# Small experts' result rows: an accumulating scatter in DRAM in place of one-hot matmuls

## The chip, the cores and the metric

The kernel runs on one core of a Trainium2 chip. The core has five engines with a queue of instructions each: TensorE (PE, with its weight loads as PEld), VectorE (DVE), ScalarE (ACT), GpSimd (POOL) and SyncE (SP, which here only issues DMAs). They run side by side and order themselves by semaphores alone. The metric is the time of one execution in device microseconds.

## What is computed

Two layers, each cross-attention and then a feed-forward block, on x of 8 batches x 100 tokens x 256. Only the last block, a mixture of 64 experts, is touched. With T = 800 tokens it is, in the reference's words:

```
coef = zeros((T, 64)).at[arange(T)[:, None], topk_idx].add(topk_w)   # 8 experts of a token
g = einsum('th,ehi->tei', x, Wg)            # hidden 128 per expert
u = einsum('th,ehi->tei', x, Wu)
h = silu(g) * u * coef[:, :, None]
moe_out = einsum('tei,eih->th', h, Wd)
out = residual + moe_out + shared_expert
```

Most experts are chosen by few tokens: on the inputs of the reference 30 experts have any token at all, and 13 of these have more than 128.

## The kernel before

**Dense and small experts.** The experts that have tokens are sorted, the big ones first. A pass of the loop handles four of them: two *dense* ones, for which all 800 tokens are computed, and two *small* ones of at most 128 tokens, for which only the tokens in question are. `n_used` holds twice the number of passes; the list `fours` of 0, 4, 8, ... is compared with the larger of twice the big experts and the experts in use (L2128 to L2137), so a pass is counted for every four. There are 8 passes in this execution (the row of L2166 stands 128 times, 16 to a pass).

**High and low parts.** Every float32 product is made of three fp32r matmuls: high x high, high x low, low x high. ACT makes the high parts (a copy that rounds), POOL or DVE the low parts (a subtraction). `we`, `we_high`, `we_low` are a dense expert's weights, `ws`, `ws_high`, `ws_low` a small one's (128x768 with gate, up and down side by side), two buffers of each.

**A small expert, step by step** (k = 0, 1 in one pass). `rank_rows[k]` holds for each of the 800 tokens its place among the expert's tokens, the same on all 128 partitions. DVE compares it with the partition's number and sums token numbers (`find_rows`, L2417), which gives `row_of`, the token of each of 128 places. POOL gathers these rows from DRAM (`gather`, L2368). PE transposes them, multiplies by gate and up; ACT and DVE make the hidden rows; PE transposes them and multiplies by down (`small_down`, L2208). The result has one row to a place. To add it to the sum over experts, which PE keeps transposed in four PSUM banks (`yT_ps`), ACT and DVE split it in `os_high` and `os_low`, DVE makes the one-hot matrix `spread[k]` (L2424), and PE multiplies both parts by it (`small_spread`, L2218): 16 matmuls of 400 columns in a pass.

**Order of the work.** Each engine's list is written out by hand, at the end of `pe_experts1`, `act_experts1`, `pool_experts1` and `dve_experts1`. PE: gate and up of both dense experts, their four halves of down with the small experts' steps in between, and `small_spread` last. DVE: `find_rows`, then two reads of the expert list into registers (`value_load`), the dense hidden halves (`hidden`: L2406 multiplies by the token's weight, L2411 by up), `spread_rows` in the middle, then the small experts' steps and `small_low`. ACT: each dense half is a silu (L2277) and a high part (L2282), with `split_small` (L2287, a small expert's high weights) behind the second and the third silu. POOL: low parts of the dense experts' down weights, `gather`, low parts of the hidden halves (L2355) with those of the small experts' weights (L2360) between them, and low parts of the next gate and up weights. SP loads weights, token weights and ranks for the next pass in a list of its own; `load_small` is at its start and waits until the low part of the weights before has been made.

## Time and profile before

| what | value |
|---|---|
| median of 3 runs | 730.88 us (730.49 to 732.94) |
| the profiled execution | 732.75 us, its span 731.0 us, 1.75 us around it |
| mean granted clock of TensorE | 0.94 |
| PE, DVE, ACT, POOL busy | 87%, 54%, 55%, 33% of the span |
| the loop over experts | from 557.65 us to 720.89 us of the span, 8 passes |
| one pass | 19.68 us, but for the first |

The page of a profile gives busy shares over the whole span; the loop fills its last quarter, so what bounds it is read from views of the loop alone: a table of engines by stretch, and the timelines of single engines over one pass. In these timelines the first number is the start in the span, the second the duration. A row's bracket gives the idle time of its engine before it and what ended that. Memory is carved from a few arenas, so a dense expert's hidden rows and weights stand in these rows as `v_all`, the product of silu and token weight as `kT_all`; the line tells which it is.

### The profile page before, as it was taken

Reading aid. Unit: us, or ns where it says so; the run is one execution under the profiler, and the core shown is the slowest. Engines: PE = TensorE matmul, PEld = TensorE weight load, DVE = VectorE, ACT = ScalarE, POOL = GpSimd, SP = SyncE. Lnnn points to the kernel's source line nnn. Section 1 sums busy time; section 2 is a strip of 40 time slices with the busy share of each in tenths; the row PEclk is TensorE's granted clock in tenths of the full one; section 3 lists DMA queues with packets and bytes.
Section 4 is the critical chain, followed back from the end, with each engine's and each line's share of the span. In section 5 each row is a group of like instructions: output and inputs, shape, how many; then the busy total and the mean of one; then the engine's idle time right before and its main releaser. Section 6 shows DMA issues by size and latency. Waiting matters only on the chain.

```text
span 731.0 us, 15087 instructions
## 1 busy us (share of the span) xinstructions
PE 638.7 (87%) x4762; PEld 512.4 (70%) x4763; DVE 391.9 (54%) x1171; ACT 400.2 (55%) x952; POOL 242.0 (33%) x307
## 2 busy tenths in 40 slices
PE   3999889999751989998999999998696999999995
PEld 2877566666450888976878666665464999999995
DVE  5222467777643111118898745555774665566662
ACT  1454689989641333245667788686331555545442
POOL 5011455555218000001110000000044787787771
PEclk9999599999955999999999999999599999999999
DMA  6118000000086388403120010000106645555552
GB/s 146 46 31 270 7 2 2 2 2 2 1 263 214 121 282 264 149 32 85 32 53 1 8 42 1 1 2 1 32 14 170 180 141 159 155 144 148 144 143 67
DMA packets 66838, 65.11 MB, mean 89 GB/s; under 512 B 10424, under 2 KB 60373, under 8 KB 66662
## 3 DMA queue, kind: packets, MB, share of 16 engines
q1 hardware_dynamic: 62204, 58.06, 26.5%
q0 software_dynamic: 1824, 4.32, 2.3%
q10 hardware_dynamic: 2762, 2.11, 1.0%
q8 instruction: 28, 0.46, 0.3%
q14 instruction: 20, 0.16, 0.1%
HBM read 56.17 MB, written 8.29 MB: 88 GB/s over the span
## 4 chain that ended last, share of the span: by engine, by line
PE 69%; ACT 10%; DVE 7%; issue 5%; DMA 3%; POOL 3%; SPq 2%; DVEq 1%; POOLq 0%; ACTq 0%
ACT probs L767 4%; PE psum L1119 4%; PE psum L1106 4%; PE psum L2218 3%; PE psum L2166 3%; PE psum L2168 3%; PE psum L2167 3%; PE psum L615 3%; PE psum L629 3%; PE psum L1593 3%; PE psum L706 3%; PE psum L1615 3%; PE psum L1602 3%; DMA v_all<-in_L_ffn_W_dram 3%; PE psum L696 2%
## 5 line engine op out<-in xcount | busy, mean ns | idle before, releaser
L767 ACT ACTIVATE probs<-probs,negmax 100x361 f32<-100x361 f32 x128 | 68.9, 587 | 10.7 <-POOL probs L812 10.6
L820 DVE TENSOR_SCALAR_CACHE_REDUCE probs<-psum 100x361 f32<-100x361 f32 x128 | 60.7, 531 | 19.4 <-PE psum L696 19.4
L706 PEld LDWEIGHTS psum<-ident,probs 100*128 100x128 f32 (+1 forms) x384 | 40.4, 159 | 27.6 <-issue 20.4
L706 PE MATMUL psum<-ident,probs 100*128 100x100 f32 (+1 forms) x384 | 48.9, 266 | 11.2 <-ACT probsT L775 4.8
L1147 ACT ACTIVATE kT_all<-psum,kT_all 128x128 f32<-128x128 f32 x88 | 25.2, 369 | 51.6 <-PE psum L1106 51.6
L812 POOL TENSOR_SCALAR probs<-probs 100x722 f32<-100x722 f32 x64 | 50.5, 789 | 5.1
L2347 POOL TENSOR_TENSOR we_low<-v_all,we_high 128x512 fp32r<-128x512 f32 (+1 forms) x34 | 46.0, 1373 | 17.1 <-ACT we_high L2271 12.7
L1106 PE MATMUL psum<-kT_all,v_all 128*128 128x128 f32 x352 | 43.3, 283 | 8.5 <-DMA v_all<-in_L_ffn_W_dram 3.4
L2166 PE MATMUL psum<-xT_high,we_high 128*128 128x400 f32 x128 | 45.2, 353 | 5.5 <-DVE v_all L2411 4.1
L1106 PEld LDWEIGHTS psum<-kT_all,v_all 128*128 128x128 f32 x352 | 42.1, 198 | 11.2 <-issue 7.0
L2057 POOL TENSOR_TENSOR xT_low<-kT_all,xT_high 128x1600 fp32r<-128x1600 f32 x1 | 3.6, 3567 | 131.1 <-ACT xT_high L2034 131.1
L2167 PE MATMUL psum<-xT_low,we_high 128*128 128x400 f32 x128 | 44.7, 349 | 0.0
L2168 PE MATMUL psum<-xT_high,we_low 128*128 128x400 f32 x128 | 44.7, 349 | 0.0
L1119 PE MATMUL psum<-v_all,kT_all 128*128 128x256 f32 x176 | 39.9, 380 | 0.5 <-DMA v_all<-in_L_ffn_W_dram 0.5
L1666 ACT ACTIVATE probs<-probs,negmax 100x362 f32<-100x362 f32 x64 | 37.6, 595 | 3.3 <-DVE negmax L1713 3.3
L2355 POOL TENSOR_TENSOR h_low<-v_all,h_high 128x400 fp32r<-128x400 f32 x32 | 33.7, 1054 | 12.1 <-ACT h_high L2282 12.1
L1119 PEld LDWEIGHTS psum<-v_all,kT_all 128*128 128x128 f32 x176 | 32.6, 190 | 4.7 <-issue 0.8
L2282 ACT ACTIVATE h_high<-v_all 128x400 fp32r<-128x400 f32 x32 | 17.2, 538 | 34.0 <-DVE v_all L2411 34.0
L1713 DVE CUSTOM_DVE_ANT_0 probs<-psum,ctx_nat 100x362 f32<-100x362 f32 x64 | 31.0, 529 | 7.4 <-issue 5.3
L696 PE MATMUL psum<-kT_all,qT_all 32*100 32x361 f32 x256 | 30.1, 542 | 3.6 <-DVE probs L820 2.0
L2406 DVE TENSOR_TENSOR kT_all<-psum,kT_all 128x400 f32<-128x400 f32 x32 | 18.3, 573 | 27.8 <-ACT psum L2277 26.3
L809 POOL TENSOR_SCALAR negmax<-row_top 100x2 f32<-100x2 f32 x64 | 14.1, 221 | 53.9 <-DVE probs L820 51.4
(420 smaller groups left out, 1691.5 us busy)
## 6 DMA issues: line engine op xcount, KB each, us to landing
v_all<-in_L_ffn_W_dram SPq DMA_DIRECT2D x16, 1024.0 KB, 7.8
kT_all<-coefT_dram SPq DMA_DIRECT2D x18, 400.0 KB, 3.7
v_all<-in_L_ffn_Wg_dram SPq DMA_DIRECT2D x34, 128.0 KB, 2.2
v_all<-in_L_ffn_Wu_dram SPq DMA_DIRECT2D x34, 128.0 KB, 2.3
v_all<-in_L_ffn_Wd_dram SPq DMA_DIRECT2D x34, 128.0 KB, 2.3
ctx_nat<-in_ctx_dram SPq DMA_DIRECT2D x16, 192.0 KB, 2.5
xs_dram<-zeros SPq DMA_DIRECT2D x1, 2048.0 KB, 7.7
rank_rows<-rank_dram SPq DMA_DIRECT2D x18, 100.0 KB, 3.0
```

Source lines behind the costliest of these rows:

```text
L696: last = nc.tensor.matmul(psum[0:NQ, strip, 0:NKV], q0_all[at, r, c, b * NQ:(b + 1) * NQ], A0.kT[at, c, b * NKV:(b + 1) * NKV], start=True ...
L706: last = nc.tensor.transpose(pT_ps[0:rows[t], t, hh * NQ:(hh + 1) * NQ], probs[:, n % NPB, hh, t * P:t * P + rows[t]], ident[0:NQ, 0:NQ])
L767: last = nc.scalar.activation(row, row, ACT.Exp, bias=negmax[:, n % NPB, hh:hh + 1])
L812: nc.gpsimd.tensor_scalar(pair, pair, CLAMP, -CLAMP, ALU.min, ALU.max).then_inc(A0.clamped, 1)
L820: last = nc.vector.tensor_scalar(probs[:, n % NPB, hh, 0:NKV], psum[0:NQ, n % 2 * 2 + hh, 0:NKV], -CLAMP, None, ALU.max, ALU.max, accum_ou ...
L1106: last = nc.tensor.matmul(hid_ps[m // 4][:, m % 4, :], w1_e[p][:, c, m * P:(m + 1) * P], xsT[:, c, :], start=(c == 0), stop=(c == 1))
L1119: last = nc.tensor.matmul(ys_ps, hT[:, m, :], w2_e[p][:, m, :], start=(m == 0), stop=(m == HC - 1))
L1666: last = nc.scalar.activation(row, row, ACT.Exp, bias=negmax[:, n % NPB, hh:hh + 1], scale=-1.0, accum_out=sums[:, b % 2, 2 * s + hh:2 * s ...
L2166: nc.tensor.matmul(ps, we_high[p][:, col], xT_high[:, c, tok], start=(c == 0), stop=False)
L2167: nc.tensor.matmul(ps, we_high[p][:, col], xT_low[:, c, tok], start=False, stop=False)
L2168: last = nc.tensor.matmul(ps, we_low[p][:, col], xT_high[:, c, tok], start=False, stop=(c == 1))
L2347: nc.gpsimd.tensor_tensor(we_low[p][:, cols], we[p][:, cols], we_high[p][:, cols].bitcast(F32), ALU.subtract).then_inc(we_split, 1)
```

## The change

- `small_spread`, `spread_rows` and `small_low` are gone, with `spread`, `os_high` and `os_low`. ACT copies the result rows to `os_rows[k]` as they are, and POOL adds them to `sum_dram`, a copy of the residual in DRAM, by an indirect DMA that accumulates (`add_rows`). Places without a token point to 128 spare rows behind the 800 (`spare_row`), one for each partition.
- The two scatters of a pass follow one another: `add_first` adds small expert 0 at the end of POOL's pass; `add_second` adds small expert 1 of that pass in the middle of the next, once the first has landed. `keep_rows` (DVE) copies `row_of` to `to_row` once the second has landed. An expert with no tokens has to stand last in the list, so two more places are counted (`least`): 30 + 2 fills the same 8 passes of four.
- `split_small` of the low parts moves from POOL to DVE, where `spread_rows` was, small expert 1 first. On ACT the high part of small expert 1 moves to the front, ahead of the first silu.
- `load_rank` waits for `find_rows` and no longer for `spread_rows`. SP stores the residual in `sum_dram` before the loop and loads it back behind it; the last addition of DVE waits for that, and the store of the output for the last scatter.
- Several semaphores are merged (`router_step`, `x_split`), with the same waits.

```diff
-    slot_col = carve_as("slot_col", keys_at, at_k, P, 1, F32, 8)
-    row_of = carve_as("row_of", keys_at, at_k, P, 2, U32, 8)
-    row_sum = carve_as("row_sum", keys_at, at_k, P, 4, F32, 8)
+    slot_consts = carve_as("slot_consts", keys_at, at_k, P, 2, F32, 8)
+    slot_col, spare_row = slot_consts[:, 0:1], slot_consts[:, 1:2]
+    slot_rows = carve_as("slot_rows", keys_at, at_k, P, 4, U32, 8)
+    row_of, to_row = slot_rows[:, 0:2], slot_rows[:, 2:4]
+    row_sum = carve_as("row_sum", keys_at, at_k, P, 2, F32, 8)
...
-    spread = [carve_r(f"spread{k}", qm_at, at_m, (B * NQ,)) for k in range(2)]
...
-    os_high = [carve_r(f"os_high{k}", qm_at, at_m, (D,)) for k in range(2)]
-    os_low = [carve_r(f"os_low{k}", qm_at, at_m, (D,)) for k in range(2)]
+    os_rows = [carve_as(f"os_rows{k}", qm_at, at_m, P, D, F32, D) for k in range(2)]
...
-    xc_dram = nc.dram_tensor("xc_dram", [B * NQ, XC], F32, kind="Internal").ap()
+    xc_dram = nc.dram_tensor("xc_dram", [B * NQ + P, XC], F32, kind="Internal").ap()
+    sum_dram = nc.dram_tensor("sum_dram", [B * NQ + P, D], F32, kind="Internal").ap()
...
+    SMALL_STEPS = OUT_TAKEN
...
+        spare = slice(B * NQ, B * NQ + P)
+        sp.dma_start(sum_dram[spare, :], zeros[:, :]).then_inc(xs_cleared, 16)
+        sp.dma_start(xc_dram[spare, 0:D], zeros[:, :]).then_inc(xs_cleared, 16)
+        sp.dma_start(xc_dram[spare, D:XC], zeros[:, 0:E1]).then_inc(xs_cleared, 16)
...
+        sp.dma_start(sum_dram[0:B * NQ, :].rearrange("(b q) d -> q b d", b=B), x[:, 1:B + 1, :]).then_inc(tables_stored, 16)
...
-        def load_rank(i, k, n):
-            sp.wait_ge(spread_ready, 2 * i + k + 1)
+        def load_rank(i, k, n, first=False):
+            if not first:
+                sp.wait_ge(row_of_ready, 3 * i + k - 2)
...
-            sp.wait_ge(ws_low_ready, 2 * i + k + 1)
+            sp.wait_ge(ws_low_ready[k], i + 1)
...
+        for k in range(2):
+            sp.wait_ge(rows_added[k], 8 * total)
+        sp.dma_start(x[:, 1:B + 1, :], sum_dram[0:B * NQ, :].rearrange("(b q) d -> q b d", b=B)).then_inc(x_loaded, 16)
         for p in range(2):
             sp.wait_ge(coef_loaded[p], 8 * total + 16)
             sp.wait_ge(rank_loaded[p], 8 * total + 16)
+        sp.wait_ge(rows_added[0], 8 * total + 16)
...
-        nc.gpsimd.iota(token_of, [[1, B * NQ]], base=0, channel_multiplier=0, allow_small_or_imprecise_dtypes=True
+        nc.gpsimd.iota(spare_row, [[1, 1]], base=B * NQ, channel_multiplier=1, allow_small_or_imprecise_dtypes=True
                        ).then_inc(consts_ready, 1)
+        nc.gpsimd.iota(token_of, [[1, B * NQ]], base=-B * NQ, channel_multiplier=-1, allow_small_or_imprecise_dtypes=True
+                       ).then_inc(consts_ready, 1)
+        nc.gpsimd.memset(os_rows[1], 0.0)
 
...
-        step(dve, nc.vector.tensor_tensor(least, dense_n, some_n, ALU.max))
+        step(dve, nc.vector.scalar_tensor_tensor(least, some_n, 2.0, dense_n, ALU.add, ALU.max))
...
+                if p == 0 and half == 1:
+                    for k in range(2):
+                        pe.wait_ge(small_step[k], SMALL_STEPS * i + SMALL_STEPS)
...
-        def small_spread(i, k):
-            pe.wait_ge(spread_ready, 2 * i + k + 3)
-            pe.wait_ge(small_step[k], SPREAD * (i + 1) + OUT_LOW)
-            for c in range(2):
-                for part in (os_high[k], os_low[k]):
-                    for half in range(2):
-                        last = nc.tensor.matmul(yT_ps[2 * half + c], part[:, c * P:(c + 1) * P],
-                                                spread[k][:, half * HT:(half + 1) * HT], start=False, stop=False)
-            last.then_inc(small_step[k], 1)
...
-                        for k in range(2):
-                            small_spread(i, k)
...
-            act.wait_ge(small_step[k], SPREAD * (i + 1) + OUT_IN_PSUM)
-            nc.scalar.activation(os_high[k], os_ps[k], ACT.Copy).then_inc(small_step[k], 1)
+            act.wait_ge(small_step[k], SMALL_STEPS * (i + 1) + OUT_IN_PSUM)
+            act.wait_ge(rows_added[k], 16 * i + 16)
+            nc.scalar.activation(os_rows[k], os_ps[k], ACT.Copy).then_inc(small_step[k], 1)
...
                             split_down(i, p)
+                        split_small(i, 1)
                         silu(i, 0, 0)
                         high(i, 0, 0)
                         silu(i, 0, 1)
                         split_small(i, 0)
                         high(i, 0, 1)
                         silu(i, 1, 0)
-                        split_small(i, 1)
                         high(i, 1, 0)
...
-        def split_small(i, k):
-            pool.wait_ge(ws_high_ready, 2 * i + k + 1)
-            nc.gpsimd.tensor_tensor(ws_low[k], ws[k], ws_high[k].bitcast(F32), ALU.subtract).then_inc(ws_low_ready, 1)
+        def turn_taken(k):
+            nc.gpsimd.tensor_tensor(pool_turn[:, k:k + 1], ones_row[0:1, 0:1], ones_row[0:1, 0:1], ALU.mult)
+
+        def add_rows(k, rows):
+            nc.gpsimd.indirect_dma_start(
+                out=sum_dram, out_offset=bass.IndirectOffsetOnAxis(ap=to_row[:, k:k + 1], axis=0),
+                in_=rows, in_offset=None, compute_op=ALU.add).then_inc(rows_added[k], 16)
+
+        def add_first(i):
+            pool.wait_ge(to_row_ready, i + 2)
+            pool.wait_ge(small_step[0], SMALL_STEPS * (i + 1) + OUT_TAKEN)
+            turn_taken(1)
+            add_rows(0, os_rows[0])
+
+        def add_second(i):
+            pool.wait_ge(rows_added[0], 16 * i + 16)
+            pool.wait_ge(small_step[1], SMALL_STEPS * i + OUT_TAKEN)
+            turn_taken(2)
+            add_rows(1, os_rows[1])
 
...
+        pool.wait_ge(to_row_ready, 1)
+        add_rows(0, zeros[:, :])
...
                         gather(i)
-                        for k in range(2):
-                            hidden(i, 0, k)
-                            split_small(i, k)
+                        hidden(i, 0, 0)
+                        add_second(i)
+                        hidden(i, 0, 1)
                         for half in range(2):
                             hidden(i, 1, half)
                         for p in range(2):
                             split(i + 1, p, 0, slice(0, WGU))
+                        add_first(i)
 
...
-            nc.vector.tensor_copy(row_of, row_sum[:, 0:2]).then_inc(row_of_ready, 1)
-
-        def spread_rows(i, k):
-            dve.wait_ge(small_step[k], SPREAD * i + SPREAD)
-            nc.vector.tensor_scalar(spread[k], rank_rows[k], slot_col[:, 0:1], None, ALU.is_equal, ALU.add,
-                                    accum_out=row_sum[:, 2 + k:3 + k]).then_inc(spread_ready, 1)
+            nc.vector.tensor_scalar(row_of, row_sum[:, 0:2], spare_row[:, 0:1], None, ALU.add).then_inc(row_of_ready, 1)
+
+        def keep_rows(i):
+            dve.wait_ge(rows_added[1], 16 * i + 16)
+            nc.vector.tensor_copy(to_row, row_of).then_inc(to_row_ready, 1)
+
+        def split_small(i, k):
+            dve.wait_ge(ws_high_ready, 2 * i + 2 - k)
+            nc.vector.tensor_tensor(ws_low[k], ws[k], ws_high[k].bitcast(F32), ALU.subtract).then_inc(ws_low_ready[k], 1)
...
-        def small_low(i, k):
-            dve.wait_ge(small_step[k], SPREAD * (i + 1) + OUT_HIGH)
-            nc.vector.tensor_tensor(os_low[k], os_ps[k], os_high[k].bitcast(F32), ALU.subtract).then_inc(small_step[k], 1)
...
-                        for k in range(2):
-                            spread_rows(i, k)
+                        for k in (1, 0):
+                            split_small(i, k)
...
-                        for k in range(2):
-                            small_low(i, k)
+                        keep_rows(i)
+        dve.wait_ge(x_loaded, 32)
```

How three lists stand now, numbers being buffers. First **ACT at the start of a pass** (`we_high` a dense expert's down weights, the `psum` row a silu, `ws_high` a small expert's high weights), before:

```order
L2271 ACTIVATE we_high_107<-v_all 128x256
L2275 REGISTER_ALU
L2276 ISA
L2277 ACTIVATE psum<-psum 128x400
L2280 REGISTER_ALU
L2282 ACTIVATE h_high_110<-v_all 128x400
L2275 REGISTER_ALU
L2276 REGISTER_ALU
L2277 ACTIVATE psum<-psum 128x400
L2285 ISA
L2286 ISA
L2287 ACTIVATE ws_high_77<-v_all 128x768
```

and of the change:

```order
L2278 ACTIVATE we_high_103<-v_all 128x256
L2292 ISA
L2293 ISA
L2294 ACTIVATE ws_high_78<-v_all 128x768
L2282 REGISTER_ALU
L2283 ISA
L2284 ACTIVATE psum<-psum 128x400
L2287 REGISTER_ALU
L2289 ACTIVATE h_high_106<-v_all 128x400
```

The weights of small expert 1 (`ws_high_78`), which came behind the third silu, now stand ahead of the first.

**DVE at the end of a pass** (`hsT_low` the low hidden rows, `os_low` the low result rows), before:

```order
L2438 TENSOR_TENSOR hsT_low_91<-psum,hsT_high_89 128x128 [waits small_step0]
L2438 TENSOR_TENSOR hsT_low_92<-psum,hsT_high_90 128x128 [waits small_step1]
L2442 REGISTER_ALU
L2443 TENSOR_TENSOR os_low_95<-psum,os_high_93 128x256 [waits small_step0]
L2443 TENSOR_TENSOR os_low_96<-psum,os_high_94 128x256 [waits small_step1]
L2456 UNCONDITIONAL_BRANCH
```

and of the change (`slot_rows` holds `row_of` and `to_row`):

```order
L2467 TENSOR_TENSOR hsT_low_89<-psum,hsT_high_87 128x128 [waits small_step0]
L2467 TENSOR_TENSOR hsT_low_90<-psum,hsT_high_88 128x128 [waits small_step1]
L2450 COPY slot_rows<-slot_rows 128x2 [waits rows_added1]
L2483 UNCONDITIONAL_BRANCH
L2481 REGISTER_ALU
```

Two subtractions that waited for ACT have become one copy that waits for a scatter.

**POOL between the dense hidden halves** (`h_low`), before:

```order
L2355 TENSOR_TENSOR h_low_112<-v_all,h_high_110 128x400 [waits y1_in_psum]
L2359 REGISTER_ALU
L2360 TENSOR_TENSOR ws_low_79<-v_all,ws_high_77 128x768 [waits ws_high_ready]
L2353 REGISTER_ALU
L2355 TENSOR_TENSOR h_low_112<-v_all,h_high_110 128x400 [waits y1_in_psum,h1_high_ready]
```

and of the change:

```order
L2363 TENSOR_TENSOR h_low_108<-v_all,h_high_106 128x400 [waits y1_in_psum]
L2381 ISA
L2382 REGISTER_ALU [waits rows_added0]
L2367 TENSOR_TENSOR pool_turn<-ones_row 1x1 [waits small_step1]
L2370 DMA sum_dram<-os_rows_92,slot_rows 928x256
L2361 REGISTER_ALU
L2363 TENSOR_TENSOR h_low_108<-v_all,h_high_106 128x400 [waits y1_in_psum,h1_high_ready]
```

The second `h_low`, for which PE waits, now stands behind a scatter and a wait for the scatter before it.

## Rows read from the trace of the kernel before

**Rows 1.** Busy time by engine in one steady pass (PE, PEld, DVE, ACT, POOL).

```profile
622.44:642.12 19.68, 19.36 (x113) 18.70 (x113) 12.28 (x26) 9.66 (x22) 15.35 (x14) 1.00 0.55 149
```

**Rows 2.** Timeline of DVE over one steady pass: start, duration, engine, line, operation.

```profile
624.35 0.57 DVE L2406 TENSOR_TENSOR kT_all<-psum,kT_all 128x400 f32<-128x400 f32 x1 [1.48 <-ACT psum L2277]
...
627.95 1.04 DVE L2424 TENSOR_SCALAR_CACHE_REDUCE spread<-rank_rows,slot_col 128x800 fp32r<-128x800 uint8 x1
...
632.22 0.57 DVE L2406 TENSOR_TENSOR kT_all<-psum,kT_all 128x400 f32<-128x400 f32 x1 [1.00 <-ACT psum L2277]
...
633.47 0.75 DVE L2429 TENSOR_TENSOR xsT_low<-psum,xsT_high 128x256 fp32r<-128x256 f32 x2
...
637.34 0.29 DVE L2438 TENSOR_TENSOR hsT_low<-psum,hsT_high 128x128 fp32r<-128x128 f32 x1 [0.25 <-ACT hsT_high L2299]
638.35 0.83 DVE L2443 TENSOR_TENSOR os_low<-psum,os_high 128x256 fp32r<-128x256 f32 x2 [0.73 <-ACT os_high L2303]
639.43 1.05 DVE L2417 SCALAR_TENSOR_TENSOR matches<-rank_rows,slot_col,v_all 128x800 f32<-128x800 uint8 x1 [0.25 <-issue]
...
640.41 1.52 DVE L2417 SCALAR_TENSOR_TENSOR matches<-rank_rows,slot_col,v_all 128x800 f32<-128x800 uint8 x1
...
641.97 0.58 DVE L2420 CAST row_of<-row_sum 128x2 uint32<-128x2 f32 x1
644.03 0.57 DVE L2406 TENSOR_TENSOR kT_all<-psum,kT_all 128x400 f32<-128x400 f32 x1 [1.48 <-ACT psum L2277]
```

**Rows 3.** Timeline of PE, end of the same pass and start of the next.

```profile
639.22 0.53 PE L2218 MATMUL psum<-spread,os_high 128*128 128x400 f32 x2
...
642.12 0.35 PE L2166 MATMUL psum<-xT_high,we_high 128*128 128x400 f32 x1
```

**Rows 4.** Timelines of ACT and DVE in the first pass.

```profile
560.31 0.48 ACT L2277 ACTIVATE psum<-psum 128x400 f32<-128x400 f32 x1
...
563.35 0.17 DVE L2420 CAST row_of<-row_sum 128x2 uint32<-128x2 f32 x1
565.00 0.57 DVE L2406 TENSOR_TENSOR kT_all<-psum,kT_all 128x400 f32<-128x400 f32 x1 [1.48 <-issue]
```

**Rows 5.** Timeline of DVE, PE and SP, from the last pass to the output's store.

```profile
703.12 0.57 DVE L2406 TENSOR_TENSOR kT_all<-psum,kT_all 128x400 f32<-128x400 f32 x1 [1.48 <-ACT psum L2277]
...
720.89 0.95 PE L2251 MATMUL psum<-zeros 128*128 128x1 f32 x8
...
722.84 2.48 DVE L2475 TENSOR_TENSOR x<-x,psum 100x512 f32<-100x512 f32 x4 [4.90 <-PE psum L2258]
724.23 1.43 SPq L2493 DMA_DIRECT2D out_dram<-x  x2
```

**Rows 6.** SP's queue, first pass and a steady one; then issue to landing at L1912.

```profile
564.84 0.34 SPq L1912 DMA_DIRECT2D v_all<-in_L_ffn_Wd_dram  x1
...
638.22 0.35 SPq L1912 DMA_DIRECT2D v_all<-in_L_ffn_Wd_dram  x1
...
DMA to landing us min/median/max: 2.0/2.2/2.8
```

**Rows 7.** Groups of POOL and ACT in the loop: count, busy us, mean ns, idle before.

```profile
L2355 POOL TENSOR_TENSOR h_low<-v_all,h_high 128x400 fp32r<-128x400 f32 x32 | 33.7, 1054 | 12.1 <-ACT h_high L2282 12.1
L2360 POOL TENSOR_TENSOR ws_low<-v_all,ws_high 128x768 fp32r<-128x768 f32 x16 | 29.6, 1847 | 0.1
L2368 POOL DMA_INDIRECT x_rows<-xc_dram,row_of x16 | 15.5, 966 | 6.2 <-issue 6.2
L2287 ACT ACTIVATE ws_high<-v_all 128x768 fp32r<-128x768 f32 x16 | 13.2, 824 | 0.0
```

**Rows 8.** Timeline of POOL beside DVE's matches of rows 2.

```profile
639.54 2.99 POOL L2347 TENSOR_TENSOR we_low<-v_all,we_high 128x256 fp32r<-128x256 f32 x2 [1.79 <-ACT we_high L2271]
```

**Rows 9.** Indirect DMAs, us to landing: the gather's median, then the scatter at L1013.

```profile
x_rows<-xc_dram,row_of POOLq DMA_INDIRECT x16, 3.9
...
DMA to landing us min/median/max: 4.0/5.7/6.9
```

86 lines of the change are left out of this document (44 added, 42 removed).

## The prediction

> **What bounds the kernel now.** I read the loop alone. First the table of engines over one steady pass of 19.68 us [rows 1]: PE is busy for 19.36 us of it, POOL for 15.35, DVE for 12.28, ACT for 9.66. That looks like a PE bound, and the edit takes matmuls from PE. Then the timeline of PE [rows 3]: the scatter by one-hot matmuls takes from 639.22 to 642.12, 2.90 us of each pass, and the next pass's first matmul follows at once. If PE were all that counts, the pass would fall to 16.78 us.
>
> The timeline of DVE over the same pass [rows 2] tells more. DVE is idle for a third of the pass, but its steps form a ring, each of which waits for another engine's answer to the step before. Cut into pieces, from one pass's first multiplication (L2406) to the next one's:
>
> - 624.35 to 627.95: the first dense expert's two halves, 3.60 us
> - to 633.47: the two one-hot masks (1.04 us each) and the second expert's halves, 5.52
> - to 637.63: low rows, hidden rows, low hidden rows, each handed to PE and ACT and back, 4.16
> - to 639.18: the wait for `os_high` and the two `os_low`, 1.55
> - to 639.43: the loop's branch, 0.25
> - to 642.55: `find_rows`, 3.12
> - to 644.03: idle, 1.48
>
> The sum is 19.68, as it must be. The reader is to see that the last 1.48 us isn't a wait for ACT, though the bracket says so: in the first pass ACT had done its silu at 560.79, long before, and DVE still stood for 1.48 us behind the cast of `row_of` that ended at 563.52 [rows 4]. It is the two reads of the expert list into registers. So DVE's ring has no slack either. PE and this ring are both full, and taking work from PE alone would give nothing; what counts is what the ring becomes.
>
> **The ring after the change, piece by piece.**
>
> - The dense halves (3.60) and the small steps (4.16) stay, as does the branch (0.25) and the register reads (1.48).
> - The masks go, the subtractions `ws_low` come. Subtractions of this width on DVE have no row here. Bounds: the mask of 800 elements is spaced 0.97 us, and a match of 800 elements with two inputs takes 1.05 [rows 2]; 768 elements are in between 0.93 and 1.01. I take 0.95 each: the piece is 5.5 as before.
> - `os_low` and the wait for ACT go: -1.55. `keep_rows`, a copy of 128x2, comes. The nearest rows are the casts of the same shape, 0.17 us [rows 4] and 0.58 [rows 2]. I take 0.30.
> - `find_rows` stays, but what it collides with moves. In the pass shown the second match takes 1.52 instead of 1.05 and the cast 0.58 instead of 0.17, while POOL's two subtractions `we_low` take 2.99 us [rows 2, 8]. In the change POOL first issues `add_first`, so these subtractions start later and meet the end of `find_rows` only. Bounds 2.30 (no collision) and 3.12 (all of it); I take 2.85.
>
> Sum: 3.60 + 5.5 + 4.16 + 0.30 + 0.25 + 2.85 + 1.48 = 18.1 us, between 17.45 and 18.55. PE needs 16.78 of that and will wait about 1.3 us in each pass.
>
> **POOL** loses two subtractions of 1.85 us and gets two scatters. The gather's DMA is its nearest price: 0.97 us [rows 7], and with the 1x1 operation ahead and the gaps some 1.9 each. So its 15.35 us stay about that, inside 18.1. The second `h_low` now starts behind `add_second` instead of behind a `ws_low` of 1.85 us: no later, as long as the first scatter has landed.
>
> **Weights of the small experts: a second ring.** ACT now wants small expert 1's weights ahead of the first silu. SP issues the last of them at 638.22 [rows 6], behind the token weights, for which it waits until DVE's last L2406 of the pass ends at 632.79 [rows 2]. The ring: SP from there 5.43 us, landing 2.2 [rows 6], ACT's copy 0.82 [rows 7], silu 0.49, DVE from 624.35 to 632.79 8.44. Sum 17.4 us, at a landing of 2.8 us 18.0. It is just inside 18.1 and is no bound, but nothing covers it any more.
>
> In the **first pass** nothing covers it at all. The last weights of small expert 1 were issued at 564.84 [rows 6] and land at 567.04; then 0.82 and 0.49 put the first multiplication at about 568.4 instead of 565.00 [rows 4]: **+3.4 us**.
>
> **The end.** The last pass loses its one-hot matmuls: -2.9. The residual comes back from DRAM while PE does the last pass's second half; DVE's last addition [rows 5] follows 2 us after PE's last matmul, so I cost it at nothing. The output's store waits for the last scatter: it starts about 0.6 us before PE's last matmul, with 4.0 to 6.9 us to landing [rows 9], and the store was issued 3.34 us after PE's next instruction [rows 5]: a delay of 0 to 3 us; I take +1.0. Stores ahead of the loop lie beside routing work and other loads: nothing.
>
> **Number of passes.** Two more places could cost a ninth pass of 18 us. With 30 experts in use, 32 places make 8 passes as before: nothing.
>
> **The sum.** First multiplication of the first to the last pass: 565.00 to 703.12 [rows 4, 5], 138.1 us for seven passes; now 7 x 18.1 = 126.7: -11.4. With +3.4, -2.9 and +1.0 the change is **-9.9 us**. The profiled execution took 732.75 us and would take 722.9; it lies 1.9 above the median of the runs, 730.88, so I predict **721.0 us**. With 17.45 us for a pass and no wait at the end it is -15.5 (715), with 18.55, a late first landing (+0.6) and 3 us at the end -4.2 (727).
>
> **A rule weighed.** The trace shows DVE and POOL stretching each other where both read two SBUF tensors [rows 2, 8]. The Trainium skill, SBUF — State Buffer, "Who interferes with whom", says that such a pair shares one read port as an exclusive lock: the one that comes second is blocked for the whole of the other's instruction. This case's stretched rows agree with that. By such blocking `ws_low`, moved from POOL to DVE, would collide anew with POOL's `h_low`; the third rival prices that at 736 us, where the sum from the rows, with no collision there, gives 721.
>
> **The rivals.**
>
> *PE alone bounds.* If the DVE ring has slack that I don't see, the pass is 16.78 us: 7 x 16.78 = 117.5, -20.6 + 3.4 - 2.9 + 1.0 = -19.1, 712 us. For it: no idle time of PE in the timeline; against it: the 1.48 us of register reads with ACT long done.
>
> *The weights land late.* A transfer of 3.5 us instead of 2.2 makes the second ring 18.7 us and the first pass 1.3 us later: -7.2 + 4.7 - 2.9 + 1.0 = -4.4, 726 us. For it: scatters add traffic just when these loads run. Against: the longest landing at L1912 is 2.8 us.
>
> *The lock gives all back.* Each `ws_low` on DVE waits for one `h_low` of 1.05 us [rows 7]: a pass of 20.2 us, 141.4 for seven: +3.3 + 3.4 - 2.9 + 1.0 = +4.8, 736 us, slower. It decides above 0.7 us for each subtraction. For it: the stretched rows above. Against: at that point of its pass POOL issues DMAs and waits for `h_high` for part of the time.
>
> *The scatters are slow.* `add_first`, `add_second` and `keep_rows` follow one another round the loop: a pass cannot be shorter than two landings and about 1.5 us (twice 0.65 for the 1x1 operation and its gap, and the copy). No accumulating DMA is in the trace. Bounds: a gather lands in 3.9 us, a plain scatter in 4.0 to 6.9 with eight in a row [rows 9]: at most 15.3 us for a pass, hidden. If the accumulation reads first and then writes, 3.9 + 5.7 = 9.6 us: a pass of 20.7 us, +6.8 + 1.5 = +8.3, 739 us, slower. It decides above 9.0 us. The Trainium skill, DMA: Bandwidth & Descriptors, "Rules for kernel authors", says that an accumulating DMA reads its destination and writes it later, and has to be waited for; no run here shows its time.
>
> *No effect* (the change doesn't do what it says) would need the one-hot matmuls to stay; they are gone from PE's list, so I give it nothing.
>
> **Chances.** The forecast 0.58, PE alone 0.12, late weights 0.12, the lock 0.09, slow scatters 0.09. The range 712 to 730 takes in the first three and the milder half of the lock. A measurement of this kernel tells about 0.3% (2.2 us) from no change. Faster by more than that: the first three, less a tail, 0.80; the same 0.05, from a mild lock or scatters just above 9 us; slower 0.15.
>
> **What would show it.** A steady pass of 18.1 us from L2432 to L2432 (the first multiplication's new line) with PE waiting some 1.3 us in it, and DVE without slack: `keep_rows` right behind the low hidden rows, `find_rows` of less than 3.1 us, 1.5 us of register reads. In the first pass ACT waits for weights until about 567. I am wrong if `keep_rows` or POOL's `add_second` waits for `rows_added` (scatters), if `ws_low` takes much over 1 us (lock), or if ACT waits for weights in every pass (second ring).

## The result, and the profile after

The changed kernel takes **726.52 us** (median; 724.76 to 727.03) against 732.74 for the kernel before, measured again beside it: ratio 0.9923, 95% interval 0.9904 to 0.9942. By the medians it is 6.2 us faster where 9.9 were forecast; the time lies inside the range. The profiled executions say the same: 726.52 us against 732.75, with spans of 724.7 and 731.0 us.

The page's totals of the changed kernel, then the table of engines over one steady pass (us; PE, PEld, DVE, ACT, POOL busy and count, clock, DMA share, GB/s), which answers to [rows 1]:

```profile
span 724.7 us, 14858 instructions
PE 618.8 (85%) x4634; PEld 488.5 (67%) x4635; DVE 388.7 (54%) x1148; ACT 398.6 (55%) x952; POOL 249.0 (34%) x326
```

```profile
623.83:642.21 18.38, 16.96 (x98) 15.79 (x97) 11.62 (x23) 9.47 (x22) 16.12 (x17) 1.00 0.68 173
```

PE now idles for 1.4 us in a pass; POOL, forecast to stay at 15.35, has 16.12. The timeline of DVE over that pass, which answers to [rows 2]:

```profile
623.83 0.58 DVE L2432 TENSOR_TENSOR kT_all<-psum,kT_all 128x400 f32<-128x400 f32 x1 [1.53 <-ACT psum L2284]
...
627.43 2.85 DVE L2454 TENSOR_TENSOR ws_low<-v_all,ws_high 128x768 fp32r<-128x768 f32 x2
...
633.79 0.75 DVE L2458 TENSOR_TENSOR xsT_low<-psum,xsT_high 128x256 fp32r<-128x256 f32 x2
...
637.64 0.29 DVE L2467 TENSOR_TENSOR hsT_low<-psum,hsT_high 128x128 fp32r<-128x128 f32 x1 [0.24 <-ACT hsT_high L2306]
637.85 0.24 DVE L2450 COPY slot_rows<-slot_rows 128x2 uint32<-128x2 uint32 x1
638.32 1.05 DVE L2443 SCALAR_TENSOR_TENSOR matches<-rank_rows,slot_consts,v_all 128x800 f32<-128x800 uint8 x1 [0.23 <-issue]
...
640.39 0.23 DVE L2446 TENSOR_SCALAR slot_rows<-row_sum,slot_consts 128x2 uint32<-128x2 f32 x1
642.21 0.57 DVE L2432 TENSOR_TENSOR kT_all<-psum,kT_all 128x400 f32<-128x400 f32 x1 [1.59 <-ACT psum L2284]
```

`keep_rows` (L2450) stands right behind the low hidden rows and waits for no scatter, and `find_rows` is short, as forecast. What isn't as forecast is the pair of `ws_low`: 2.85 us for two that I put at 0.95 each. DVE's timeline of a stretch that holds only the first splits the pair; POOL's timeline beside it, and behind that the same `h_low` in the kernel before:

```profile
627.43 1.98 DVE L2454 TENSOR_TENSOR ws_low<-v_all,ws_high 128x768 fp32r<-128x768 f32 x1
```

```profile
626.50 0.99 POOL L2392 DMA_INDIRECT x_rows<-xc_dram,slot_rows  x1 [0.30 <-issue]
627.51 1.07 POOL L2363 TENSOR_TENSOR h_low<-v_all,h_high 128x400 fp32r<-128x400 f32 x1
628.52 0.94 POOL L2367 TENSOR_TENSOR pool_turn<-ones_row 1x1 f32<-1x1 f32 x1
629.62 2.15 POOL L2370 DMA_INDIRECT sum_dram<-os_rows,slot_rows  x1 [0.16 <-issue]
```

```profile
626.44 1.06 POOL L2355 TENSOR_TENSOR h_low<-v_all,h_high 128x400 fp32r<-128x400 f32 x1 [0.47 <-ACT h_high L2282]
```

The first `ws_low` needs 1.98 us, one `h_low` more than 0.95; then POOL's 1x1 operation, 0.18 us where it meets nothing, takes 0.94 beside DVE's work. The two meet because POOL is later: its first `h_low` starts 3.68 us behind the first multiplication (627.51 - 623.83), against 2.09 before (626.44 - 624.35), and `ws_low` starts 3.60 behind it.

The other sign that the forecast named is there too. ACT waits for the weights of small expert 1 in every pass, here 0.79 us in the next one:

```profile
640.94 0.85 ACT L2294 ACTIVATE ws_high<-v_all 128x768 fp32r<-128x768 f32 x1 [0.79 <-DMA v_all<-in_L_ffn_Wd_dram]
```

The first pass, ACT and DVE, answering to [rows 4]:

```profile
567.13 0.84 ACT L2294 ACTIVATE ws_high<-v_all 128x768 fp32r<-128x768 f32 x1 [7.45 <-DMA v_all<-in_L_ffn_Wd_dram]
567.88 0.49 ACT L2284 ACTIVATE psum<-psum 128x400 f32<-128x400 f32 x1
```

```profile
568.40 0.58 DVE L2432 TENSOR_TENSOR kT_all<-psum,kT_all 128x400 f32<-128x400 f32 x1 [4.94 <-ACT psum L2284]
```

The end (all engines), answering to [rows 5]; the last pass's first multiplication is at 697.17,

```profile
712.58 0.35 PE L2199 MATMUL psum<-h_low,we_high 128*128 128x400 f32 x1
714.17 1.04 PE L2258 MATMUL psum<-zeros 128*128 128x1 f32 x8 [1.25 <-issue]
715.54 1.96 PE L2265 MATMUL psum<-ident,kT_all 128*100 128x128 f32 x16 [0.32 <-ACT kT_all L2348]
716.65 2.48 DVE L2502 TENSOR_TENSOR x<-x,psum 100x512 f32<-100x512 f32 x4 [5.32 <-PE psum L2265]
718.03 1.43 SPq L2520 DMA_DIRECT2D out_dram<-x  x2
```

and, of PE in the kernel before, the last matmul ahead of the one-hot ones:

```profile
717.81 0.34 PE L2180 MATMUL psum<-h_low,we_high 128*128 128x400 f32 x1
```

| from the spans, us | forecast | measured |
|---|---|---|
| first multiplication of the first pass | +3.4 | 568.40 - 565.00 = +3.40 |
| seven passes | 7 x 18.1 - 138.1 = -11.4 | 128.77 - 138.12 = -9.35 |
| from the last pass on | -2.9 + 1.0 = -1.9 | 27.53 - 27.88 = -0.35 |
| sum | -9.9 | -6.3 |

### The profile page after: what moved, and what is told of

Read it like the earlier page. It is cut to its first block, busy times and chain, and to the rows that moved or that the text cites. A ratio compares the mean times of both kernels' runs of the same rounds, so it can differ in the third digit from the quotient of the medians.

```text
span 724.7 us, 14858 instructions
## 1 busy us (share of the span) xinstructions
PE 618.8 (85%) x4634; PEld 488.5 (67%) x4635; DVE 388.7 (54%) x1148; ACT 398.6 (55%) x952; POOL 249.0 (34%) x326
## 4 chain that ended last, share of the span: by engine, by line
PE 52%; ACT 11%; POOL 10%; issue 10%; DVE 10%; DMA 3%; SPq 1%; DVEq 1%; POOLq 0%; ACTq 0%
ACT probs L769 4%; PE psum L1112 4%; PE psum L1125 4%; PE psum L617 3%; PE psum L631 3%; PE psum L1599 3%; PE psum L1621 3%; PE psum L1608 3%; PE psum L708 3%; DMA v_all<-in_L_ffn_W_dram 3%; PE psum L1647 2%; PE psum L698 2%; POOL sum_dram L2370 2%; POOL we_low L2355 2%; POOL h_low L2363 2%
## 5 line engine op out<-in xcount | busy, mean ns | idle before, releaser
L822 DVE TENSOR_SCALAR_CACHE_REDUCE probs<-psum 100x361 f32<-100x361 f32 x128 | 60.7, 531 | 19.1 <-PE psum L698 19.1
L708 PE MATMUL psum<-ident,probs 100*128 100x100 f32 (+1 forms) x384 | 48.1, 264 | 11.4 <-ACT probsT L777 4.8
L2363 POOL TENSOR_TENSOR h_low<-v_all,h_high 128x400 fp32r<-128x400 f32 x32 | 37.9, 1307 | 12.7 <-ACT h_high L2289 12.6
L2355 POOL TENSOR_TENSOR we_low<-v_all,we_high 128x512 fp32r<-128x512 f32 (+1 forms) x34 | 39.6, 1298 | 3.8 <-ACT we_high L2274 3.8
L2432 DVE TENSOR_TENSOR kT_all<-psum,kT_all 128x400 f32<-128x400 f32 x32 | 18.3, 571 | 31.7 <-ACT psum L2284 30.7
L2370 POOL DMA_INDIRECT sum_dram<-os_rows,slot_rows x16 | 33.8, 2114 | 2.5 <-issue 2.5
```

The source lines that it names most:

```text
L708: last = nc.tensor.transpose(pT_ps[0:rows[t], t, hh * NQ:(hh + 1) * NQ], probs[:, n % NPB, hh, t * P:t * P + rows[t]], ident[0:NQ, 0:NQ])
L822: last = nc.vector.tensor_scalar(probs[:, n % NPB, hh, 0:NKV], psum[0:NQ, n % 2 * 2 + hh, 0:NKV], -CLAMP, None, ALU.max, ALU.max, accum_ou ...
L2355: nc.gpsimd.tensor_tensor(we_low[p][:, cols], we[p][:, cols], we_high[p][:, cols].bitcast(F32), ALU.subtract).then_inc(we_split, 1)
L2363: nc.gpsimd.tensor_tensor(h1_low[p][:, tok], h1T[:, tok], h1_high[p][:, tok].bitcast(F32), ALU.subtract).then_inc(h1_ready, 1)
L2370: nc.gpsimd.indirect_dma_start(out=sum_dram, out_offset=bass.IndirectOffsetOnAxis(ap=to_row[:, k:k + 1], axis=0), in_=rows, in_offset=None ...
```

## The experiments

Each was timed beside the kernel before; ratios are to that (the changed kernel: 0.9923). "Pass" is the mean of the last six of the seven distances between first multiplications, unless said otherwise: 18.35 us in the changed kernel, 19.70 before. The pass is the safest measure. Two things outside the loop differ from one profiled execution to the next: SP's first load of a small expert's weights goes out anywhere from 559.10 to 561.70 us of the span, and the final transposes on PE take from 1.95 to 3.63 us, by the granted clock (last section).

**Two rings.** Theory: DVE's ring and the second ring (loads, ACT's split, silu, DVE) are both full. First the loads alone:

```diff
-                        for k in range(2):
+                        for k in (1, 0):
                             load_small(i, k, small_at(sp, total, i, k))
```

> SP loads the weights of small expert 1 ahead of those of small expert 0, in the order in which ACT takes them; nothing else changes. Theory R (two rings bind together: DVE's own and the second ring, within 0.1 us of each other): in the first pass the last load of small expert 1 is issued some 2.3 us earlier, so the first multiplication L2432 comes at about 566 instead of 568.4; the passes stay at 18.3 to 18.4, since DVE's ring is as full as before. 723.5 us against 726.5 of the changed kernel. Rival L (late weights alone make the pass longer than forecast): the passes fall by 0.3 us or more too, 721 us or less. Rival P (POOL bounds the pass): as R, only the first pass gains.

724.84 us, ratio 0.9885 (0.9870 to 0.9900); pass 18.32, first multiplication 565.55. ACT waits for weights in the first pass alone, yet the pass is no shorter. (Of the 2.85 us by which the first multiplication is earlier, half is the edit's: SP's first small load went out 1.43 us earlier, before the edit can act.)

Then the register reads alone: one between the halves of each dense expert.

```diff
-                        small = [dve.value_load(expert_list[0:1, bass.ds(small_at(dve, total, i, k), 1)], min_val=0,
-                                                max_val=E1 - 1) for k in range(2)]
-                        hidden(i, 0)
+                        small = []
+                        hidden(i, 0, lambda: small.append(read_small(i, 0)))
...
-                        hidden(i, 1)
+                        hidden(i, 1, lambda: small.append(read_small(i, 1)))
```

> DVE's two reads of the expert list into registers move from ahead of the first multiplication into the two idle gaps of 1.00 us between the halves of each dense expert; SP's order is that of the change. Theory R: DVE's ring falls to about 16.9 us, but the second ring (SP's loads, ACT's split, silu, DVE) holds the pass at 18.2 to 18.3, so 725.5 us, hardly less than 726.5. Rival D (DVE's ring alone bounds, the weights matter in the first pass only): a pass of 16.9 to 17.2, 717 us. Rival P (POOL bounds): 726.5.

726.77 us, 0.9913 (0.9899 to 0.9926); pass 18.31. Nothing: ACT's wait for weights is left in every pass. Both together:

> The two edits before together: small expert 1 loaded first, and DVE's register reads in the gaps. Theory R: now both rings are shorter, and the two together give far more than the sum of each alone: a pass of 17.0 to 17.4 (PE 16.8, POOL about 17), first multiplication at about 565, 715 us. Rival P: POOL's own sequence (16.1 us busy and some 2 us of waits and gaps in a pass of 18.38) holds the pass at 18.2 or more: 722.5 us. Rival L: no more than with the loads alone.

720.55 us, 0.9818 (0.9803 to 0.9834); pass 17.46. Neither edit shortens the pass by more than 0.04 us, and the two together take 0.89 us from it. That is what two full rings look like. The time lies between the theory's 715 and rival P's 722.5; most of what is missing is the wait at the end, told of below. The steady pass of the version with both, DVE, then POOL:

```profile
618.53 0.57 DVE L2433 TENSOR_TENSOR kT_all<-psum,kT_all 128x400 f32<-128x400 f32 x1 [0.81 <-ACT psum L2284]
...
622.13 2.69 DVE L2458 TENSOR_TENSOR ws_low<-v_all,ws_high 128x768 fp32r<-128x768 f32 x2
...
635.97 0.58 DVE L2433 TENSOR_TENSOR kT_all<-psum,kT_all 128x400 f32<-128x400 f32 x1 [0.81 <-ACT psum L2284]
```

```profile
622.93 1.06 POOL L2363 TENSOR_TENSOR h_low<-v_all,h_high 128x400 fp32r<-128x400 f32 x1
623.96 0.90 POOL L2367 TENSOR_TENSOR pool_turn<-ones_row 1x1 f32<-1x1 f32 x1
```

**The lock.** On top of both edits, the first `ws_low` goes into the gap of the first dense expert, where POOL issues gathers:

```diff
-                        hidden(i, 0, lambda: small.append(read_small(i, 0)))
-                        for k in (1, 0):
-                            split_small(i, k)
+                        hidden(i, 0, lambda: split_small(i, 1))
+                        split_small(i, 0)
```

> As the run before, and the first ws_low moves into the gap of 1.00 us between the halves of the first dense expert, where POOL issues its gathers; the register reads go to the second expert's gap and to the wait ahead of hs. Theory R with the lock (ws_low is stretched from 0.95 to 1.4 us because POOL's h_low reads two SBUF tensors at the same time): the one in the gap takes 0.95 to 1.05 us and costs the ring nothing; DVE's ring falls below 16 us, and PE or POOL set a pass of 16.8 to 17.2: 713 us. Rival (the stretching has nothing to do with POOL): the ws_low in the gap takes 1.4 us as before. Rival P: 722.5 us.

722.38 us, 0.9843 (0.9823 to 0.9863); pass 17.86: worse than without. Four lines of its profile:

```profile
639.91 1.43 DVE L2458 TENSOR_TENSOR ws_low<-v_all,ws_high 128x768 fp32r<-128x768 f32 x1
642.51 0.95 DVE L2458 TENSOR_TENSOR ws_low<-v_all,ws_high 128x768 fp32r<-128x768 f32 x1
...
645.49 0.57 DVE L2438 TENSOR_TENSOR v_all<-kT_all,psum 128x400 f32<-128x400 f32 x1 [1.32 <-POOL h_low L2363]
```

```profile
640.73 1.51 POOL L2392 DMA_INDIRECT x_rows<-xc_dram,slot_rows  x1 [0.21 <-ACT h_high L2289]
642.55 1.76 POOL L2392 DMA_INDIRECT x_rows<-xc_dram,slot_rows  x1 [0.30 <-issue]
```

I missed that `ws_low` holds up the gathers: 1.51 and 1.76 us instead of 1.02 and 0.99, so POOL's `h_low` is late and DVE waits 1.32 for it. The second `ws_low`, which has nothing but a gather beside it, takes 0.95, my forecast's price.

The opposite on POOL, on top of a version told of below (reload in halves): `add_second` ahead of both `h_low`, with one more wait of POOL ahead of the loop.

```diff
-                        hidden(i, 0, 0)
                         add_second(i)
-                        hidden(i, 0, 1)
+                        for half in range(2):
+                            hidden(i, 0, half)
```

> As the run with the reload in halves, and POOL issues add_second first and makes both h_low of the first dense expert after it. Theory Lock (in the changed kernel the first ws_low of a pass takes 1.98 us and the second 0.95, because the first meets POOL's h_low of 1.07 us): while POOL issues the scatter nothing of it reads two SBUF tensors, so the pair takes 1.9 to 2.0 us instead of 2.7, pool_turn 0.18 instead of 0.92, and the scatter is stretched at most as the gathers were in the run with ws_low in the gap; the pass falls by 0.5 or more, 714 us. Rival (the first ws_low is slow for another reason, such as its weights having just been written by ACT): the pair takes 2.7 us as before.

723.55 us, 0.9871 (0.9856 to 0.9885); pass 18.56. The lock is as the theory says, the time isn't:

```profile
625.00 1.82 DVE L2462 TENSOR_TENSOR ws_low<-v_all,ws_high 128x768 fp32r<-128x768 f32 x2
...
629.47 0.57 DVE L2442 TENSOR_TENSOR v_all<-kT_all,psum 128x400 f32<-128x400 f32 x1 [2.17 <-POOL h_low L2366]
```

```profile
625.82 0.18 POOL L2370 TENSOR_TENSOR pool_turn<-ones_row 1x1 f32<-1x1 f32 x1
626.16 2.14 POOL L2373 DMA_INDIRECT sum_dram<-os_rows,slot_rows  x1 [0.16 <-issue]
```

The pair takes 1.82 us with no `h_low` beside it. But `h_low` now stands behind the scatter, and DVE waits 2.17 us for it.

**What the addition costs.** The changed kernel with scatters that write:

```diff
-                in_=rows, in_offset=None, compute_op=ALU.add).then_inc(rows_added[k], 16)
+                in_=rows, in_offset=None).then_inc(rows_added[k], 16)
```

> The changed kernel, but the scatters write their rows instead of adding them, so the residual is overwritten in the rows of the small experts: the price of the accumulation. Theory Hidden (landings of 5.2 to 6.1 us are covered, nothing waits for them): POOL's time for a scatter and the time are as in the changed kernel, 726.5 us, and the landing is 3 to 4 us, shorter by the read. Rival (the adding DMA is what takes POOL 1.6 to 2.2 us against 1.0 for a gather, and POOL's sequence is on the chain): the scatters take POOL 1.0 us each, the pass falls by 1 us, 719 us.

720.70 us, 0.9835 (0.9821 to 0.9850); pass 17.74, between 17.14 and 18.37. "Hidden" falls: the landings are covered (median 3.8 us against 5.6 with the addition), but POOL's own time isn't. The last scatter of each kernel, which has POOL for itself, changed kernel first:

```profile
712.36 1.59 POOL L2370 DMA_INDIRECT sum_dram<-os_rows,slot_rows  x1 [0.16 <-issue]
```

```profile
706.13 1.00 POOL L2370 DMA_INDIRECT sum_dram<-os_rows,slot_rows  x1 [0.16 <-issue]
```

So an addition costs POOL 0.59 us. Without it POOL is earlier, and in the pass of 17.14 (from 638.54) `h_low` starts 2.69 us behind the first multiplication and is nearly done when `ws_low` begins:

```profile
642.13 1.85 DVE L2454 TENSOR_TENSOR ws_low<-v_all,ws_high 128x768 fp32r<-128x768 f32 x2
```

```profile
641.23 1.06 POOL L2363 TENSOR_TENSOR h_low<-v_all,h_high 128x400 fp32r<-128x400 f32 x1
```

How much of the gain is POOL's earlier work and how much lighter DMA traffic isn't separated. (1.4 us of the span is an earlier start of the loop, 559.49 against 560.88 for SP's first small load.)

**Each half alone.** Scatters with `ws_low` left on POOL, in its old places:

```diff
                         hidden(i, 0, 0)
+                        split_small(i, 0)
                         add_second(i)
                         hidden(i, 0, 1)
+                        split_small(i, 1)
```

> One half of the change alone: the accumulating scatters stay, ws_low goes back to POOL behind h_low, and ACT's split of small expert 1 behind the third silu, as in the kernel before. Theory R: first multiplication at about 565; DVE's ring loses the two ws_low (2.8 us) but POOL gets two subtractions of 1.85 us and its pass becomes 16.1 - 1.5 + 3.7 us of work and some 1.5 of gaps, 19.5 to 20.3 us: about 733 us, no gain over the kernel before. Rival S (the scatters make the whole gain, the move of ws_low none): a pass of 17 to 18, 718 us.

732.07 us, 0.9987 (0.9976 to 0.9999); pass 19.61 with POOL's `ws_low` at 2.13 us each; POOL is busy for 18.45 of 19.50 us in the pass from 602.25. And the other half, masks and one-hot matmuls kept:

```diff
+                        for k in (1, 0):
+                            split_small(i, k)
                         for k in range(2):
                             spread_rows(i, k)
```

> The other half of the change alone: the kernel before with its one-hot matmuls and masks, and both ws_low on DVE, ACT's split of small expert 1 ahead of the first silu, GpSimd without them. Theory R: DVE's ring, which is 19.2 us in the kernel before (the run without the spread matmuls), gets a pair of 1.9 to 2.9 us: a pass of 21.1 to 22.1, seven of them +10 to +17 us, and the first multiplication 3.4 us later: 747 to 753 us, slower. Rival P (POOL bounds the kernel before, and is relieved of 3.7 us): 720 us or less.

757.42 us, 1.0339 (1.0319 to 1.0359); pass 22.30, a little beyond the theory's bound: the pair, 2.68 us, comes about on top of the old pass of 19.70 and not of DVE's ring of 19.22. One half gains 0.1%, the other loses 3.4%, both together gain 0.8%: the scatters pay by taking the masks and `os_low` from DVE, and only with `ws_low` off POOL.

**PE relieved alone.** The kernel before, with 2 narrow one-hot matmuls in a pass instead of 16:

```diff
-            for c in range(2):
-                for part in (os_high[k], os_low[k]):
...
+            nc.tensor.matmul(yT_ps[3][:, 0:2], os_low[k][:, P:2 * P], spread[k][:, 0:2], start=False, stop=False
+                             ).then_inc(small_step[k], 1)
```

> The kernel before, but of the 16 one-hot matmuls of 400 columns in a pass (2.90 us on PE) only one of 2 columns for each small expert is left, so that the output lacks the small experts; all else, the masks and the low parts of the results too, is done. Theory R (before, PE and DVE's ring are both full, and taking work from PE alone gives nothing in the loop): steady passes of 19.6 to 19.7 as before, and 1.5 to 2.5 us at the end alone: 731 us against 733. Rival (PE alone sets the pass): 16.9 us each, 711 us.

730.08 us, 0.9967 (0.9954 to 0.9980); pass 19.22. Of 2.9 us less work on PE in a pass 0.48 come back: DVE's ring holds the rest, as forecast, but it isn't quite what I read it to be. (The profiles' spans differ by 3.7 us: the first multiplication comes 2.2 earlier, seven passes save 2.5, the end is 1.05 longer at a lower clock.) The end of `find_rows` on DVE, and the end of the loop on PE:

```profile
639.10 0.57 DVE L2416 CAST row_of<-row_sum 128x2 uint32<-128x2 f32 x1
640.71 0.57 DVE L2402 TENSOR_TENSOR kT_all<-psum,kT_all 128x400 f32<-128x400 f32 x1 [1.03 <-issue]
```

```profile
713.24 0.34 PE L2215 MATMUL psum<-spread,os_low 128*128 128x2 f32 x2
716.07 1.86 PE L2247 MATMUL psum<-zeros 128*128 128x1 f32 x8 [2.48 <-issue]
```

**What holds 17.4 us, and the end.** Four steps on top of both edits. ACT's split of small expert 1 behind the first silu:

```diff
-                        split_small(i, 1)
                         silu(i, 0, 0)
+                        split_small(i, 1)
                         high(i, 0, 0)
```

> As the run with both edits (loads in ACT's order, register reads in the gaps), and ACT's split_small of expert 1 goes from ahead of the first silu to right behind it, into ACT's wait of 1.41 us ahead of h_high. In that run's steady pass of 17.44 us DVE still stands 0.81 us ahead of the first multiplication, because silu waits behind this split. Theory R: DVE's ring falls to 16.6 us, PE's 16.8 sets a pass of 16.8 to 17.0, first multiplication at 565: 717 us against 720.5. Rival P (POOL, which waits little by now, sets the pass): 17.4 as before, 720 us.

718.62 us, 0.9794 (0.9775 to 0.9812); pass 17.46, unchanged, so theory R fails. The first multiplication comes at 563.75, but the first pass then waits for the same weights: the second pass starts at 583.78, and at 583.60 without the edit. But SP's first small load went out at 561.64 here and at 559.11 there, so that from the loads on the second pass comes 2.35 us earlier here. The end is shorter too, by the reload: 10.6 us from its issue to DVE's first addition with both edits, 8.5 here. The medians' 1.9 us can't be put down to one of the two. The wait with both edits:

```profile
710.78 2.48 DVE L2505 TENSOR_TENSOR x<-x,psum 100x512 f32<-100x512 f32 x4 [8.33 <-DMA x<-sum_dram]
```

So the reload was tried in two halves:

```diff
+        for k, done in enumerate((x_loaded, w1x_loaded)):
+            half = slice(k * B // 2, (k + 1) * B // 2)
...
+            if k == 2:
+                dve.wait_ge(w1x_loaded, 128)
```

> As the run before, and the residual comes back from DRAM in two halves with a semaphore each, so that DVE's first two final additions wait for the first half alone. Theory E (at the end DVE waits for the reload: it was issued at 700.16 in the run with both edits and DVE's first addition began at 710.78, 3.5 us after the first transposes): 1 to 1.5 us less than the run before, since the second half still lands when the whole did. Rival (PE's exit from the loop and its transposes set the end): no difference.

(By the rows the 3.5 us of this expectation are 710.78 - 706.67 = 4.11.) 717.19 us, 0.9786 (0.9768 to 0.9805), which the times can't tell from the run before; in its profile DVE starts 0.76 us behind PE's transposes, against 1.96 there. And one eighth of the reload:

```diff
-        sp.dma_start(x[:, 1:B + 1, :], sum_dram[0:B * NQ, :].rearrange("(b q) d -> q b d", b=B)).then_inc(x_loaded, 16)
+        sp.dma_start(x[:, 1:2, :], sum_dram[0:NQ, :].rearrange("(b q) d -> q b d", b=1)).then_inc(x_loaded, 16)
```

> As the run of the two before that has the whole reload, but only the first of the eight examples is read back, so the output lacks the small experts' rows of the other seven: the price of the reload at the end. Theory E: the final additions start 0.7 us behind PE's first transposes as they did before the change, 3 to 4 us less than with the whole reload: 713.5 us. Rival: no difference, 717 us.

715.14 us, 0.9759 (0.9743 to 0.9774): by the ratios 2.6 us less than with the whole, and DVE starts 0.75 us behind the transposes. The reload is the wait at the end, for less than I expected. (In the profile PE's transposes take 2.56 us here and 1.95 with the whole reload, at a clock that falls to 0.50, so the saving is not read at equal clocks.) Then POOL's order:

```diff
-                        hidden(i, 0, 0)
+                        for half in range(2):
+                            hidden(i, 0, half)
                         add_second(i)
-                        hidden(i, 0, 1)
```

> As the run with the reload in halves, and POOL makes both h_low of the first dense expert before it issues add_second. There the steady pass is 17.45 us, and PE waits 0.67 us in each for the second h_low, which stands behind the scatter on POOL. Theory P2 (by now POOL's order is what the pass waits for): PE's wait goes, the pass falls to 16.8 to 17.0, 713.5 us against 717.2. Rival W (the second scatter, issued 1 us later, now lands so late that keep_rows and ACT's os_rows wait for it): the pass stays at 17.4 or grows to 18, 717 to 721 us.

714.86 us, 0.9760 (0.9746 to 0.9774), the lowest median of the kernels that compute everything and 1.6% ahead of the changed kernel. Yet theory P2 fails: PE's wait for `h_low` is gone, the steady pass is still 17.44, and PE waits 0.78 us for `xsT_low` instead. A gain over the run with the reload in halves isn't shown: the two intervals overlap, and the profiled execution took 717.38 us. Last, the pair taken apart:

```diff
-                        for k in (1, 0):
-                            split_small(i, k)
-                        hidden(i, 1, lambda: small.append(read_small(i, 1)))
+                        split_small(i, 1)
+                        hidden(i, 1, lambda: split_small(i, 0))
```

> As the run in which POOL makes both h_low ahead of add_second, and the two ws_low are taken apart: the one of expert 1 stays between the dense experts, the one of expert 0 goes into DVE's gap of 1.00 us between the second dense expert's halves, and the second register read behind the low rows. That run's steady pass is 17.44 us with PE waiting 0.78 us for xsT_low: the ring is DVE from the first multiplication to xsT_low (10.5 us, the pair of 2.70 us in it) and PE from there to the next pass's first PSUM. Theory M (that mixed ring, lengthened by the lock): it loses at least one ws_low of 0.95 us, and PE's own 16.7 us sets the pass: 16.7 to 16.9, 710.5 us against 714.9. Rival P (in the gap ws_low meets POOL's scatter and stretches it, as it did the gathers): POOL falls behind, 17.4 or more, 715 us.

717.32 us, 0.9794 (0.9774 to 0.9814). Two of the seven passes fall to 16.4, below the 16.8 that I gave PE, so the pair was in the ring that holds 17.4. But four others take 17.8 to 19.1, among them the one after each of these. The end of the one after the first, DVE:

```profile
648.30 0.41 DVE L2457 COPY slot_rows<-slot_rows 128x2 uint32<-128x2 uint32 x1 [0.36 <-DMA sum_dram<-os_rows,slot_rows]
...
651.05 1.95 DVE L2450 TENSOR_SCALAR slot_rows<-row_sum,slot_consts 128x2 uint32<-128x2 f32 x1
```

In all four `keep_rows` waits for the scatter, which lands in 6.3 us here (median), 3.6 us in sum, and DVE's late write of the row numbers meets POOL's `we_low` and takes 1.95 us instead of 0.23. So the slow-scatter rival, which nothing shows in the changed kernel, is felt in this order of work.

## Why the prediction was right in kind and wrong in size

**Right: the bound in the main, and the first pass.** The gain doesn't come from PE: taking the matmuls alone gives 0.33% and 0.48 us of a pass. The forecast made the pass a sum of DVE's ring, and with the second ring just as full that ring is the pass. The first multiplication, forecast for 568.4, came at 568.40 for the reason given, the late weights of small expert 1. That it agrees to the hundredth is luck: the last of these weights was issued 0.53 us earlier than in the kernel before (564.31 against 564.84), and ACT started 2.82 us behind the issue where I had put 2.2.

**A misread row.** I took the 1.48 us ahead of the first multiplication as register reads, because the first pass shows 1.48 too. Against the start of the write of `row_of` the rows differ: 0.17 + 1.48 = 1.65 in the first pass [rows 4], 0.58 + 1.48 = 2.06 in the steady one [rows 2], 0.57 + 1.03 = 1.60 with PE relieved. The reads run beside a stretched cast; the other 0.46 us was a real wait for ACT, whose silu waited for PE:

```profile
643.51 0.49 ACT L2277 ACTIVATE psum<-psum 128x400 f32<-128x400 f32 x1 [3.68 <-PE psum L2168]
```

So before, the pass went from DVE's small hidden rows through PE's tail without a gap (the last matmuls of down, the one-hot ones, the next gate and up) to this silu, and DVE's own way round, 19.22, is 0.46 us shorter. It need not be that PE is full: with both subtractions on DVE alone the same 2.05 us stand there (656.64 to 658.69), though PE is busy for only 19.58 of 22.30. The misreading cost the forecast little.

**Wrong: the pieces of the pass.** Steady pass, forecast and measured:

| piece | forecast | measured |
|---|---|---|
| dense halves | 3.60 | 3.60 |
| `ws_low` and second halves | 5.5 | 6.36 |
| small steps | 4.16 | 4.14 |
| `keep_rows` | 0.30 | 0.16 |
| branch | 0.25 | 0.23 |
| `find_rows` | 2.85 | 2.30 |
| to the first multiplication | 1.48 | 1.59 |
| sum | 18.1 | 18.38 |

The step that failed is "I take 0.95 each: the piece is 5.5 as before". The size was right for an undisturbed subtraction (0.95 for the second of the pair), but the first of a pass takes 1.98 beside an `h_low`. That is the third rival's mechanism at half its price, in one subtraction of two; the blocking that I weighed there is what the rows show (1.82 for the pair without `h_low` beside it, 2.85 with), and what decides is where POOL stands. I argued that POOL issues DMAs at that time, at 0.97 us for a scatter. It is 1.59 or more, and POOL comes to its `h_low` 1.59 us later than before; with plain scatters it comes 0.99 us earlier than that in the pass of 17.14, and the collision is gone there. That the sum still came within 0.3 us of the forecast is luck in part: `find_rows` lost all of its old collision, since `we_low` starts at 641.28, behind its end at 640.62, and that paid for two thirds of the miss. (My upper bound of 18.55 left out `keep_rows` at 0.58; with it the pieces add up to 18.8.) The second ring, forecast 0.7 us inside, is full: the longer `ws_low` is in it too. Of the 3.6 us that the change gains less than forecast, 2.05 are in the passes and 1.55 at the end.

**Wrong: the end.** Four sizes. The last pass up to its last big matmul is 0.73 us longer (712.93 - 697.17 = 15.76 against 718.15 - 703.12 = 15.03), about what `ws_low` costs in any pass. Of "-2.9" only 1.50 came: the zero matmuls followed the one-hot ones at once (720.89, 2.74 behind the last big matmul); now PE stands 1.24 us after its last matmul (2.48 with PE relieved alone). The bracket names no wait; I take it for PE's way out of the loop, no longer covered, which no run shows by itself. The reload, which I "cost at nothing", adds 0.43: DVE starts 1.11 us behind the transposes (716.65 - 715.54) against 0.68 before (722.84 - 722.16), and 0.75 with an eighth of the reload. The delay of 1.0 for the last scatter's landing didn't show: from the additions to the end of the span all is within 0.1 us of before.

**The rivals.** PE alone: refuted (pass 18.4, and 19.22 with PE relieved). Late weights: ACT waits 12.5 us for these weights in all, 7.4 of it in the first pass, so 0.7 us in each later one; but repairing that alone left the pass at 18.3. Slow scatters: landing 5.6 us, and nothing waits for it in the changed kernel; `keep_rows` does only with the pair taken apart.

## What to carry to other kernels

Where an engine's steps and a chain of loads are both full, repair both in one try: here neither alone shortened the pass, and both together took 0.89 us from it and 1% from the time. Before work goes to another engine, lay the two timelines side by side at its new place and ask what the neighbour does in that microsecond; a price from an undisturbed row is a lower bound. And when matmuls at the end of a loop go, what they covered (here a reload and 1.24 us in which PE stands) comes to light.
